# Local products in two stretches around a channel group, four buffers for the rectified groups, correlation first on VectorE

### Which function is being tuned?

```python
def _L0_conv_ref(feature, conv_w, conv_b):
    norm = jnp.sqrt(jnp.sum(feature * feature, axis=1, keepdims=True))
    fn = feature / jnp.maximum(norm, EPS)
    fp = jnp.pad(fn, ((0, 0), (0, 0), (PAD, PAD), (PAD, PAD)))
    sims = []
    for cc in range(CS):
        for r in range(CS):
            sims.append(jnp.sum(fp[:, :, r:h + r, cc:w + cc] * fn, axis=1))
    vol = jnp.stack(sims, axis=1)
    x = jnp.concatenate([feature, vol], axis=1)
    out = jnp.einsum('bihw,oi->bohw', x, conv_w) + conv_b[None, :, None, None]
    return jax.nn.relu(out)
...
def _gn(v, G=32, eps=1e-05):
    B_, C_, H_, W_ = v.shape
    g = v.reshape(B_, G, C_ // G, H_, W_)
    m = jnp.mean(g, axis=(2, 3, 4), keepdims=True)
    s = jnp.var(g, axis=(2, 3, 4), keepdims=True)
    return ((g - m) / jnp.sqrt(s + eps)).reshape(v.shape)
...
x = x + _L0_conv_ref(_gn(x), L0_conv_conv_w, L0_conv_conv_b)
x = x + _L1_conv_ref(_gn(x), L1_conv_conv_w, L1_conv_conv_b)
return x
```

### What was edited?

- The products of one unit were one stretch: both banks at the start of slot k. Now the first bank's products stand ahead of the last channel group of the slot before (AHEAD_AT = 7) and the second bank's at the start of slot k, so that a channel group lies between them. In slots 3 and 5, for which `ahead` is false, the first bank's stand at the start of the slot and the second's behind group 0. The first slots are written out alike.
- act_out has four buffers (AOUT) where it had two.
- `early` and `late` are gone: every unit's average stands behind its predecessor's products, its affine and deviations at the start of the slot, its last statistics at j = 4 to 7.
- On VectorE the correlation stands ahead of the first low tiles, and each low tile is followed by its half tile. On ScalarE the lengths stand ahead of the norm and exact tiles at j = 2.
- turn(k) stands at j = 5 where it stood at j = 6.
- The exact tile is read in the order of rows and written in bands; before it was read in bands and written in sequence.

```diff
--- before.py
+++ after.py
@@ -37,6 +37,7 @@
 TEAM = 4
 RING = 4
 XRING = 5
+AOUT = 4
 
 V_SCALE = 256.0
 W_SCALE = 1024.0
@@ -142,7 +143,7 @@
         rn_own = sb("rn_own", [QPARTS, QRUN], F32)
         corr = sb("corr", [QPARTS, QPIX], F32)
         corr_h = sb("corr_h", [QPARTS, 2, QPIX], F16)
-        act_out = sb("act_out", [P, 2, HALF], F32)
+        act_out = sb("act_out", [P, AOUT, HALF], F32)
         ident = sb("ident", [P, P], F32)
         avg = sb("avg", [P, P], F32)
         stats = sb("stats", [P, KT, 2, BN], F32)
@@ -265,22 +266,18 @@
 
         STEADY = 3
         SLOTS = UNITS + 2
-        TURN_AT = 6
+        TURN_AT = 5
         NORM_AT = 2
         W1_MAX_SLOT, W1_SLOT, W1_AT = 3, 4, 3
         HOLD = 1
         EARLY = 2
         W_ON_POOL = (range(KT), range(KT))
 
-        AVERAGE_AT, AFFINE_AT = 6, 7
-
-        def early(u):
-
-            return valid(u) and u > STEADY + 1 and (unit_layer(u) == 1 or unit_batch(u) < XRING)
-
-        def late(u):
-
-            return valid(u) and not early(u)
+        AHEAD_AT = 7
+
+        def ahead(u):
+
+            return valid(u) and u > STEADY and u != W1_SLOT + 1
 
         def group_of(k, j):
 
@@ -444,7 +441,7 @@
                 pool.wait_ge(gn_step, GN_STEPS * (u + 1))
                 for t in tiles:
                     wait(pool, low, KT * u + t - 1)
-                    pool.tensor_scalar(in_bands(v[:, t % 2, :]), by_bands(xs[:, ring_slot(unit_batch(u)), t, :]),
+                    pool.tensor_scalar(by_rows(v[:, t % 2, :]), in_rows(xs[:, ring_slot(unit_batch(u)), t, :]),
                                        affine[:, 0, t:t + 1], affine[:, 1, t:t + 1], ALU.mult, ALU.add
                                        ).then_inc(exact, 1)
 
@@ -540,15 +537,14 @@
                         if t == KT - 1:
                             last.then_inc(gram, 1)
 
-            def products(u):
+            def products(u, n):
 
                 pe.wait_ge(low, KT * (u + 1))
                 pe.wait_ge(halved, KT * (u + 1))
-                for n in range(BANKS):
-                    pe.wait_ge(band_sb, BANKS * (u - 1) + n + 1)
-                    for t in range(KT):
-                        last = bank_products(u, n, t)
-                    last.then_inc(gram, 1)
+                pe.wait_ge(band_sb, BANKS * (u - 1) + n + 1)
+                for t in range(KT):
+                    last = bank_products(u, n, t)
+                last.then_inc(gram, 1)
 
             def turn_weights(l, n):
                 pe.wait_ge(w_scaled, KT * (l + 1))
@@ -603,10 +599,10 @@
             turn(0)
             channels(0, 1)
             pe.wait_ge(w_low, W_LOWS)
-            for g in range(2, 4):
-                channels(0, g)
-
-            products(1)
+            channels(0, 2)
+            products(1, 0)
+            channels(0, 3)
+            products(1, 1)
             average(2)
             for g in range(4):
                 volume(0, g)
@@ -615,38 +611,41 @@
                 volume(0, g)
             turn(1)
 
-            products(2)
+            products(2, 0)
+            channels(1, 0)
+            products(2, 1)
             average(3)
-            for g in range(4):
+            for g in range(1, 4):
                 channels(1, g)
             for g in range(4):
                 volume(1, g)
             turn(2)
 
             for k in range(STEADY, SLOTS):
+                if k == W1_SLOT + 1:
+                    pe.wait_ge(w_low, W_LOWS * LAYERS)
                 if valid(k):
-                    if k == W1_SLOT + 1:
-                        pe.wait_ge(w_low, W_LOWS * LAYERS)
-                    products(k)
-                    if late(k + 1):
-                        average(k + 1)
+                    products(k, 1 if ahead(k) else 0)
+                if valid(k + 1):
+                    average(k + 1)
                 for j in range(GROUPS):
                     if k == W1_SLOT and j >= W1_AT:
                         turn_weights(1, j - W1_AT)
                     if j == TURN_AT and valid(k):
                         turn(k)
-                    if j == AVERAGE_AT and early(k + 2):
-                        average(k + 2)
+                    if j == AHEAD_AT and ahead(k + 1):
+                        products(k + 1, 0)
                     job = group_of(k, j)
-                    if job is None:
-                        continue
-                    u, g = job
-                    channels(u, g)
-                    if g == HOLD:
-                        for h in range(HOLD):
-                            volume(u, h)
-                    if g >= HOLD:
-                        volume(u, g)
+                    if job is not None:
+                        u, g = job
+                        channels(u, g)
+                        if g == HOLD:
+                            for h in range(HOLD):
+                                volume(u, h)
+                        if g >= HOLD:
+                            volume(u, g)
+                    if j == 0 and valid(k) and not ahead(k):
+                        products(k, 1)
 
 
         @block.scalar
@@ -679,7 +678,7 @@
             def exact_tile(u, t):
 
                 wait(act, low, KT * u + t - 1)
-                act.activation(in_bands(v[:, t % 2, :]), by_bands(xs[:, ring_slot(unit_batch(u)), t, :]), ACT.Identity,
+                act.activation(by_rows(v[:, t % 2, :]), in_rows(xs[:, ring_slot(unit_batch(u)), t, :]), ACT.Identity,
                                bias=affine[:, 1, t:t + 1], scale=affine[:, 0, t:t + 1]).then_inc(exact, 1)
 
             def band_out_of_psum(u, n):
@@ -707,8 +706,8 @@
 
                 l, m = unit_layer(u), g // 2
                 act.wait_ge(conv, GROUPS * u + g + 1)
-                wait(act, x_sum, GROUPS * u + g - 1)
-                act.activation(in_rows(act_out[:, g % 2, :]), by_rows(conv_ps[:, g % 4, :]), ACT.Relu,
+                wait(act, x_sum, GROUPS * u + g - AOUT + 1)
+                act.activation(in_rows(act_out[:, g % AOUT, :]), by_rows(conv_ps[:, g % 4, :]), ACT.Relu,
                                bias=bias[:, l, m:m + 1], scale=wdown[:, l, m:m + 1]).then_inc(relu, 1)
 
             deviations(0)
@@ -763,34 +762,32 @@
                 rectified(1, g)
 
             for k in range(STEADY, SLOTS):
-                if early(k + 1):
+                if valid(k):
+                    band_out_of_psum(k, 1 if ahead(k) else 0)
+                if valid(k + 1):
+                    deviations(k + 1)
                     norm_tile(k + 1, 0)
                     exact_tile(k + 1, 0)
-                if valid(k):
-                    band_out_of_psum(k, 0)
-                    band_out_of_psum(k, 1)
-                    if late(k + 1):
-                        deviations(k + 1)
-                        norm_tile(k + 1, 0)
-                        exact_tile(k + 1, 0)
-                    if valid(k + 1):
-                        norm_tile(k + 1, 1)
-                        exact_tile(k + 1, 1)
+                if valid(k + 1):
+                    norm_tile(k + 1, 1)
+                    exact_tile(k + 1, 1)
                 for j in range(GROUPS):
                     if k == W1_SLOT and j >= W1_AT:
                         high_weights(1, j - W1_AT)
+                    if j == NORM_AT and valid(k):
+                        lengths(k)
                     if j in (1, 2) and valid(k + 1):
                         norm_tile(k + 1, j + 1)
                         exact_tile(k + 1, j + 1)
-                    if j == NORM_AT and valid(k):
-                        lengths(k)
                     if j == TURN_AT and valid(k):
                         rows_out_of_psum(k)
-                    if j == AFFINE_AT and early(k + 2):
-                        deviations(k + 2)
+                    if j == AHEAD_AT and ahead(k + 1):
+                        band_out_of_psum(k + 1, 0)
                     job = group_of(k, j)
                     if job is not None:
                         rectified(*job)
+                    if j == 0 and valid(k) and not ahead(k):
+                        band_out_of_psum(k, 1)
 
 
         @block.vector
@@ -933,7 +930,7 @@
                 m, n = g // 2, g % 2
                 xt = xs[:, ring_slot(unit_batch(u)), m, n * HALF:(n + 1) * HALF]
                 dve.wait_ge(relu, GROUPS * u + g + 1)
-                dve.tensor_tensor(xt, xt, act_out[:, g % 2, :], ALU.add).then_inc(x_sum, 1)
+                dve.tensor_tensor(xt, xt, act_out[:, g % AOUT, :], ALU.add).then_inc(x_sum, 1)
 
             dve.memset(gram_ps[:, :, :], 0.0).then_inc(gram_clear, 1)
             for t in range(KT):
@@ -1002,18 +999,15 @@
                 added(1, g)
 
             for k in range(STEADY, SLOTS):
-                if late(k + 1):
+                if valid(k + 1):
                     unit_affine(k + 1)
-                if early(k + 2):
-                    stats_tile(k + 2, 0)
-                    stats_tile(k + 2, 1)
+                if valid(k - 1):
```

(11 more changed lines are left out.)

### What did one profiled run look like?

The page is one execution under the profiler, slowest core; times in us unless marked ns, Lnnn a source line. Parts: engine busy times, 40 slices in busy tenths (PEclk is TensorE's granted clock), DMA queues, the critical chain, the costliest instruction groups (busy, mean ns, idle before and its releaser), DMA issues.

```text
span 557.0 us, 13926 instructions
## 1 busy us (share of the span) xinstructions
PE 454.6 (82%) x5896; PEld 231.0 (41%) x5896; DVE 372.1 (67%) x869; ACT 291.4 (52%) x338; POOL 130.0 (23%) x179
## 2 busy tenths in 40 slices
PE   0349398394898888979898999589898888989996
PEld 0334153241444444444544454244444444444442
DVE  6889695779595784947669696849575775523321
ACT  1442454576483755658384847466483928413222
POOL 3533410131432113131312221131313111130300
PEclk9998699698898898999999899899898998989999
DMA  8261703440221264357564743122232315262332
GB/s 305 82 215 53 225 15 99 127 104 16 62 69 34 73 183 151 93 169 227 195 233 151 250 146 99 31 59 57 54 81 53 80 61 140 100 185 90 126 126 113
DMA packets 35013, 65.88 MB, mean 118 GB/s; under 512 B 12780, under 2 KB 22052, under 8 KB 34950
## 3 DMA queue, kind: packets, MB, share of 16 engines
q1 hardware_dynamic: 25158, 56.07, 30.5%
q0 software_dynamic: 9792, 8.92, 6.7%
HBM read 33.54 MB, written 28.87 MB: 112 GB/s over the span
## 4 chain that ended last, share of the span: by engine, by line
PE 50%; DVE 24%; ACT 9%; issue 8%; DMA 3%; SPq 2%; POOL 2%; DVEq 0%; ACTq 0%
PE conv_ps L583 40%; DVE stats L806 6%; DVE operands L853 5%; PE gram_ps L507 4%; ACT v L682 4%; ACT operands L675 4%; PE conv_ps L592 3%; DVE xs L936 3%; PE gram_ps L520 2%; DVE operands L859 2%; ACT act_out L711 1%; DMA vol<-corr_h 1%; POOL v L447 1%; PE turn_ps L473 1%; DVE mv L815 1%
## 5 line engine op out<-in xcount | busy, mean ns | idle before, releaser
L583 PE MATMUL conv_ps<-operands,wh 128*128 128x512 f16 x1024 | 337.0, 394 | 1.4 <-DVE wl L924 1.0
L583 PE MATMUL conv_ps<-operands,wl 128*128 128x512 f16 x512 | 202.1, 395 | 0.0
L711 ACT ACTIVATE act_out<-conv_ps,bias,wdown 128x512 f32<-128x512 f32 x128 | 96.8, 772 | 164.7 <-PE conv_ps L592 137.3
L583 PEld LDWEIGHTS conv_ps<-operands,wh 128*128 128x128 f16 x1024 | 104.6, 102 | 130.6 <-issue 18.3
L936 DVE TENSOR_TENSOR xs<-xs,act_out 128x512 f32<-128x512 f32 x128 | 87.0, 686 | 79.9 <-ACT act_out L711 79.9
L853 DVE TENSOR_TENSOR operands<-v,operands 128x1024 f16<-128x1024 f32 x64 | 81.5, 1274 | 53.2 <-ACT v L682 46.5
L675 ACT ACTIVATE operands<-xs,affine 128x1024 f16<-128x1024 f32 x64 | 93.1, 1461 | 11.2 <-DVE affine L846 10.6
L806 DVE BATCH_NORM_STATS2 stats<-xs 128x6 f32<-128x512 f32 x128 | 79.9, 680 | 2.7 <-DMA xs<-in_x_dram 2.5
L318 POOL DMA_DIRECT2D vol<-corr_h x48 | 35.5, 747 | 179.0 <-DVE corr_h L875 178.9
L583 PEld LDWEIGHTS conv_ps<-operands,wl 128*128 128x128 f16 x512 | 51.7, 101 | 61.2 <-issue 7.7
L682 ACT ACTIVATE v<-xs,affine 128x1024 f32<-128x1024 f32 x52 | 75.8, 1458 | 0.0
(11 more groups left out here) (70 smaller groups left out, 227.0 us busy)
## 6 DMA issues: line engine op xcount, KB each, us to landing
xs<-in_x_dram SPq DMA_DIRECT2D x32, 512.0 KB, 6.4
out_dram<-xs SPq DMA_DIRECT2D x32, 512.0 KB, 3.3
band_dram<-band SPq DMA_DIRECT2D x128, 60.0 KB, 1.9
skew<-band_dram SPq DMA_DIRECT2D x32, 222.5 KB, 3.0
vol<-corr_h POOLq DMA_DIRECT2D x48, 50.0 KB, 2.7
rows_dram<-rows SPq DMA_DIRECT2D x32, 65.8 KB
rows_dram<-rows SPq DMA_DIRECT2D x32, 63.3 KB
mirror<-rows_dram POOLq DMA_DIRECT2D x14, 110.9 KB, 2.5
```

The costliest lines, as they stand in the source:

```text
L583: pe.matmul(conv_ps[:, g % 4, :], w[:, l, t, m * P:(m + 1) * P], opnd[:, u % RING, part, t, n * HALF:(n + 1) * HALF], start=(t == 0 and w ...
L711: act.activation(in_rows(act_out[:, g % 2, :]), by_rows(conv_ps[:, g % 4, :]), ACT.Relu, bias=bias[:, l, m:m + 1], scale=wdown[:, l, m:m + ...
```

### What were the times without the change?

| what | value |
|---|---|
| median of 3 runs | 558.95 us (556.33 to 560.61) |
| profiled execution, its own time | 558.75 us |
| its span | 557.0 us |
| PE busy | 454.6 us, 82% |
| DVE busy | 372.1 us, 67% |
| ACT busy | 291.4 us, 52% |
| POOL busy | 130.0 us, 23% |
| mean granted clock of PE | 0.938 |
| chain that ended last | PE 50%, DVE 24%, ACT 9%, issue 8%, DMA 3% |
| band out of gram_ps, L689 | 32 of 565 ns |
| norm_tile, L675, and exact_tile, L682 | 1461 and 1458 ns each |
| low_tile, L853, and rectified, L711 | 1274 and 772 ns each |

### What happened to the run time?

Faster: a run takes 5.2% less time than it did.

The kernel after takes 528.25 us (median of 4 runs, 526.97 to 529.34) beside 557.64 us of the kernel before on the same chips. The ratio is 0.9475, 95% interval 0.9409 to 0.9541: 29 us faster. The profiled execution took 528.95 us, its span 527.2 us.

The account below looks back on a forecast made before the run. TensorE was taken to set the pace in the steady slots, its idle time lengthening them. Removing 20 us of issue, 23 of average and some 4 of lower clock, adding 30 of turn wait, gave 17 us less: 542 us, range 528 to 556.

Parts of the forecast that it names:

- the four terms of the forecast: Over 12 slots: 20 us of issue, 23 us of average and some 4 us of lower clock removed, 30 us of turn wait added.
- The average's wait goes: TensorE's average waiting for statistics: of 34.2 us, 23.6 at stake; one slot later the statistics are long done; 23 us removed.
- The gaps in the products go: Issue gaps inside TensorE's products: half the matmuls, with a channel group to catch up in, save up to 1.7 us a slot, 20 us.
- The turn's wait comes back: TensorE at the turn, now behind five groups: waits 2 to 3 us a slot for the neighbours, 30 us added.
- The clock: TensorE's lower clock behind the gaps: some 4 us saved over 12 slots.
- The way to a slower end: Turn wait grows to 5 us a slot: lengths waits for VectorE, the last norm tile stops products; 572 us; slower 0.10.
- The two effects that the prediction named for them: Correlation first takes vol off the path; four buffers keep ScalarE from waiting for the sums; no size given.

Follow-up runs that it names:

- the two main parts: Kernel before with products in two stretches from slot 3 on and the late order for every unit, without the smaller edits: 527.71 us, ratio 0.9439.

### Why was the prediction right, and where its terms were off?

The forecast was 542 us in a range of 528 to 556, and faster; the kernel took 528.25 us, 0.25 us inside the lower edge. The measured gain of 29 us is beside a forecast of 17. That it lies in the range is luck in part: the four terms of the forecast came out at 36 us in sum (25.4 us of gaps, 20.7 us at the average and 8.3 us of TensorE's busy time less, 18.3 us at the turn more), and 6.4 us of other waits of TensorE, which the forecast had not named, brought that back to 29.7 us, the difference of the two profiled executions.

**Main cause.** For eight of the sixteen units the average stood on TensorE a slot early, ahead of the last two channel groups of the slot, and waited there for statistics, up to 5.8 us at a time. ScalarE's passes for the next unit stand behind the rectified groups of these two, VectorE's low tiles behind the passes, and the next statistics behind the low tiles: a loop of 30.7 to 32.2 us a slot. In the same kernel before, the slots whose average stood behind the products took 28.4 to 29.5 us. With the average moved behind the last group, and the statistics left early, the kernel before takes 535.6 us, a ratio of 0.964 (0.956 to 0.972); with average and statistics both in the order of the kernel after 536.6 us, 0.961. That is 20 of the 29 us. With the products in two stretches as well, which ends the gaps of 1.7 us, and nothing else, the kernel takes 527.7 us, another 9 us less. The loop is read from the traces; that the place of the average costs these 20 us is shown by the run. Of the 23.7 us between the profiled executions with the average ahead of the two groups and behind the last, 13.0 are idle time of TensorE and 10.7 the same matmuls run longer at the lower clock.

**The average's wait goes: right.** Forecast were 23 us; the waits at the average fell from 34.2 us to 13.5 us, by 20.7. The reason given was that the statistics are long done when the average stands a slot later. They are not: in the slot that was read they ended 1.6 us before it. It suffices that the two channel groups stand ahead of the average while they are made. That the affine came late behind a sum was not the cause: with the affine alone moved forward the kernel took 555.3 us, ratio 0.9997.

**The gaps in the products go: right in the kernel after, but not a term of its own.** Forecast were 20 us; 25.4 us of issue gaps went to none. Yet the split alone made the kernel before no faster, 558.8 us, ratio 1.006 (1.002 to 1.010): the gaps went and the waits at the average and for vol grew from 15.6 to 29.1 us in slots 5 to 15. The prediction added the two gains as if each were there without the other; this step was wrong. By the medians the split makes the kernel before 2 us slower, takes 9 us off once the average stands behind the channel groups, and 20 us in the kernel after, where taking it back gives 547.9 us.

**The turn's wait comes back: right, sized too high.** Forecast were 2 to 3 us a slot, 30 us in all; measured are 22.4 us in 13 places, 1.7 us each, 18.3 us more than before. The neighbours ended about 15.8 us after the average, not 17.4: the gain on the way was 1.6 us where "about 1 us at most" was allowed. Part of it is the exact tile, read in the order of rows: three of these passes lie on that way, each 0.14 us shorter (1320 beside 1458 ns). The lengths, too, now stand behind six of ScalarE's passes where they stood behind eight, but then wait 1.7 us for VectorE. With the turn one group later the kernel takes 511.4 us, so this wait was a real price of the change.

**The clock: named, sized at half.** Forecast were 4 us; TensorE's busy time, for the same matmuls, fell from 454.6 to 446.3 us, by 8.3. Over slots 5 to 15 of the kernel before seven channel groups ran in part at 1.2 GHz, 3.6 to 4.9 us instead of 2.59, 11.2 us in sum; after, the granted clock is 2.4 GHz in this whole stretch, and lower than before in the slots ahead of it (0.85 beside 0.89 from 93 to 186 us), which takes a part back. The prediction had the 11.2 us among its gaps: it took 4.3 us a slot for these, and the trace has 3.3 us of idle time and 1.1 us of lower clock. Each fall stands behind a gap in the products or a wait at the average; the turn's waits, 2.0 us at most in this stretch, brought none. With the turn, forecast 11.7 us too dear, this term makes the gain larger than forecast. The Trainium skill, "TensorE: Matmul & The Clock Gate", section "A second HAM failure mode: psum-queue depth-cycling", tells of a kernel whose frequent short idle times between groups of matmuls make the clock fall and return, with that price paid between bursts. By that, fewer gaps give more than their own length. The traces agree in part: 11.2 us came back beside 33.2 us of idle time removed, but the 16.4 us of new waits at the turn cost no clock, and with the split alone the gaps were gone and the clock was lower (0.925 beside 0.938).

**The sum over ten slots.** Removed: 17.6 us of issue gaps, 15.1 us at the average, 0.5 us for vol, 11.2 us of half clock. Added: ten waits of 1.6 us in the mean at the turn, 16.4 us. That makes 28.0 us; measured are 308.2 us before and ten times 28.05 us after, 27.7 us less. The rest of the kernel moved little: the transposes of the second layer's weights wait 7.9 us where they waited 0.3, which the prediction did not have, and vol still holds up the first slots for 16.8 us.

**The way to a slower end did not come.** It had the lengths hold up the last norm tile until the products wait. The lengths do wait 1.7 us for VectorE in each slot, but in the slot that was read its last half tile is ready 18.0 us after the average (some 19 us were forecast, just in time), and the products that need it start 4.3 us later.

**What was thought a side matter.** Correlation first, four buffers, the lengths first and the exact tile's reading order were given no term. Beside the two main parts they seem to give nothing, 528.3 against 527.7 us; but with the turn back at its old place they are worth 11 to 16 us. In the kernel after they and the earlier turn cancel. Which of them it is stays open. The two effects that the prediction named for them are seen in slots 5 to 15: ScalarE's waits for the sums, 13.9 us before, are gone after, and so is TensorE's for vol, 9.6 us with the two main parts alone.

### What carries over to other kernels?

An instruction that waits costs not its own wait alone: look at what stands behind it in program order, and follow that through the other engines until it comes back to the statistics it waits for. If it does, the loop can set the period, and what is saved outside of it comes back as a longer wait: here the gaps in the products went and the kernel was no faster.

Where a list of edits is measured as one, try the two largest alone and together before adding up their gains, and try the small ones against them: here one of the small ones, a turn one group too early, hid 13 to 17 us.

When a gap on TensorE is to go, price the channel groups behind it too, at the length that the trace shows them to have at the lower clock.

### What did the runs show of the hardware?

- The long stretch of short matmuls (256 of them, with as many weight loads, in some 2.8 us without the gap) has a gap of 1.6 to 2.7 us put down to issue in nine of the ten slots 5 to 14 of the kernel before, and 0.2 us in the other; in two halves with thirteen long matmuls between, the kernel after has none, and the kernel with the two main parts alone has one of 0.4 us. That the instructions arrive too slowly fits this and was not measured by itself.
- The granted clock fell from 2.4 to 1.2 GHz behind seven of the idle times in slots 5 to 15 of the kernel before, the shortest of 1.7 us, and stayed up behind others as long, one of 1.9 us among them. In the kernel after, waits of 1.6 us in the mean and 2.0 at most, one in each slot from 186 to 480 us, never brought it down. What tells these apart is open.
- ScalarE's pass over 1024 float32 elements took 1458 ns when it read pairs of rows interleaved (two elements 128 bytes apart) and wrote in sequence, and 1320 ns when it read along rows and wrote interleaved. The Trainium skill, "ScalarE: Activation LUTs", section "What ACT_TABLE_LOAD costs", gives 280 ns and 0.833 ns for each element when the bias is a column, and some 93 ns for each further column, here the scale, by which a pass would be an estimated 1226 ns. The trace does not agree: both are longer and they differ by 138 ns, and the measurement decides.
